# Second layer: one carried state with a correction, squares summed on VectorE, and the experts' up products issued a unit ahead

### Which function is being tuned?

```python
xn = layernorm(x)
# mixer: 64 heads of 8, state 128, sequence 256, hidden 256, inner 512
z, xBC, dt = split(xn @ in_proj_w * mup)
xBC = silu(causal_conv4(xBC) + conv_b)          # -> x (512), B (128), C (128)
dt = softplus(dt + dt_bias);  dA = exp(dt * -exp(A_log))
for t in range(256):                             # per head
    state = state * dA[t] + outer(dt[t] * x[t], B[t])
    y[t] = C[t] @ state + D * x[t]
mixer = (y * rsqrt(mean(y * y) + eps) * norm_w * silu(z)) @ out_proj_w
# experts: 16 of width 176, the 6 best by softmax score, weights cw
for e in range(16):
    moe += cw[:, e] * (silu(xn @ w_gate[e].T) * (xn @ w_up[e].T)) @ w_down[e].T
out = x + mixer + moe
```

### Which lines change?

- States: for blocks 1 to 3 the state now holds the own tokens alone; block 0's holds the first half alone. C of all 128 own tokens is multiplied with block 0's state in one more product, scaled by the decay from the start of the own half, and added to the rest. The old result is scaled by minus the decays within the block (for block 0 by zero), and subtracted. There are four scaled copies of x in place of seven, and the decays' products are smaller or other ones.
- Squares: VectorE adds ScalarE's squares over the four tiles, and TensorE sums the one tile that is left over partitions.
- Experts: the up product is split. u of a unit is issued a unit earlier, silu(u) waits for u alone, and the gate also waits for v. On VectorE gates stand earlier in the order: gate 2 ahead of the scalings, gate 3 ahead of the scan.
- Order at the start: u of units 1 and 2 and the turning of B and of the first half of x come ahead of waits for the last convolutions; the silu of C comes after the copies of x.

```diff
@@ -1698,17 +1700,17 @@
     def pe_decays(self, pe):
         nc, n = self.nc, NH1
         pe.wait_ge(self.heads_copied, 1)
-        first, own = self.ps_heads[:, 0:NSUB * n], self.ps_heads[:, NSUB * n:(2 * NSUB - 1) * n]
-        upto = self.a_upto[:].rearrange("p b h -> p (b h)")
-
-        nc.tensor.matmul(first, self.after, self.a_tok[:, 0].unsqueeze(1).to_broadcast([P, NSUB, n]), start=True, stop=False)
-        nc.tensor.matmul(first[:, n:], self.ones, upto, start=False, stop=True)
-        mm = nc.tensor.matmul(own, self.after, upto, start=True, stop=True)
+        first, own, full = (self.ps_heads[:, i * n:j * n] for i, j in ((0, 1), (1, NSUB), (NSUB, NSUB + 1)))
+
+        nc.tensor.matmul(first, self.after, self.a_tok[:, 0], start=True, stop=True)
+        nc.tensor.matmul(own, self.after, self.a_upto[:].rearrange("p b h -> p (b h)"), start=True, stop=True)
+        nc.tensor.matmul(full, self.before, self.a_tok[:, 1], start=True, stop=False)
+        mm = nc.tensor.matmul(full, self.ident, self.a_tok[:, 1], start=False, stop=True)
         mm.then_inc(self.summed, 1)
 
     def act_decays(self, act):
         act.wait_ge(self.summed, 1)
-        self.nc.scalar.activation(self.dec[:].rearrange("p b h -> p (b h)"), self.ps_heads[:, 0:(2 * NSUB - 1) * NH1], ACT.Exp).then_inc(self.exped, 1)
+        self.nc.scalar.activation(self.dec[:].rearrange("p b h -> p (b h)"), self.ps_heads[:, 0:(NSUB + 1) * NH1], ACT.Exp).then_inc(self.exped, 1)
 
...
@@ -1719,7 +1721,8 @@
 
     def dve_cp(self, dve):
         dve.wait_ge(self.cp_turned, 1)
-        self.nc.vector.tensor_copy(self.cp_tok[:], self.ps_heads[:, 0:NH1]).then_inc(self.cp_copied, 1)
+        dve.wait_ge(self.heads_copied, 1)
+        self.nc.vector.tensor_scalar(self.cp_tok[:], self.ps_heads[:, 0:NH1], self.minus[:], None, ALU.mult).then_inc(self.cp_copied, 1)
...
-    def pe_x(self, pe, t):
-        for c in range(NE1):
-            mm = self.nc.tensor.transpose(self.ps_x[t][:, c * P:(c + 1) * P], self.conv_x[c][:, t * P:(t + 1) * P], self.ident)
-        mm.then_inc(self.x_turned, 1)
+    def pe_x(self, pe, half):
+        for t in range(TT):
+            for c in range(half * NE1 // 2, (half + 1) * NE1 // 2):
+                mm = self.nc.tensor.transpose(self.ps_x[t][:, c * P:(c + 1) * P], self.conv_x[c][:, t * P:(t + 1) * P], self.ident)
+            if half == 1:
+                mm.then_inc(self.x_turned, 1)
...
@@ -1780,10 +1785,8 @@
             dve.wait_ge(self.turns.b_turned, 1)
             dve.wait_ge(self.turns.exped, 1)
             dve.wait_ge(self.xd_made, 2)
-        parts = [(0, b)] + ([(1, NSUB - 1 + b)] if b else [])
-        for t, n in parts:
-            op = self.nc.vector.tensor_tensor(self.xdec[:, n], self.xd[:, t], self.dec[:, n].unsqueeze(2).to_broadcast([P, NH1, P1]), ALU.mult)
-        op.then_inc(self.xdec_made, 1)
+        self.nc.vector.tensor_tensor(self.xdec[:, b], self.xd[:, 1 if b else 0], self.dec[:, b].unsqueeze(2).to_broadcast([P, NH1, P1]),
+                                     ALU.mult).then_inc(self.xdec_made, 1)
...
@@ -1820,12 +1823,9 @@
         pe.wait_ge(self.turns.x_copied, TT)
         pe.wait_ge(self.xdec_made, b + 1)
         wait_after(pe, self.s_kept, b - 1)
-        flat = lambda n, k: self.xdec[0:k, n].rearrange("p h q -> p (h q)")
-        mm = self.nc.tensor.matmul(ps, self.b_tok[:, 0], flat(b, P), start=True, stop=b == 0)
-        if b:
-            k = b * Q1
-            mm = self.nc.tensor.matmul(ps, self.b_tok[0:k, 1], flat(NSUB - 1 + b, k), start=False, stop=True)
-        mm.then_inc(self.s_made, 1)
+        k = b * Q1 if b else P
+        self.nc.tensor.matmul(ps, self.b_tok[0:k, 1 if b else 0], self.xdec[0:k, b].rearrange("p h q -> p (h q)"), start=True,
+                              stop=True).then_inc(self.s_made, 1)
...
@@ -1845,6 +1845,7 @@
             own = slice(P + b * Q1, P + (b + 1) * Q1)
             mm = self.nc.tensor.matmul(self.ps[0][self.rows(b)], self.ct[:, own], self.state[:, b], start=True, stop=True, tile_position=(0, b * Q1))
         mm.then_inc(self.o_made, 1)
+        self.nc.tensor.matmul(self.ps[2], self.ct[:, OWN], self.state[:, 0], start=True, stop=True).then_inc(self.o_made, 1)
...
@@ -1878,10 +1879,14 @@
         self.nc.vector.tensor_tensor(self.m, self.m, self.ps[0][:, 0:Q1].unsqueeze(1).to_broadcast([P, NH1, Q1]), ALU.mult).then_inc(self.m_made, 1)
 
     def dve_through(self, dve):
+        by_head = lambda ap: ap.rearrange("p (h q) -> p h q", q=P1)
         dve.wait_ge(self.turns.cp_copied, 1)
-        dve.wait_ge(self.o_made, 1)
-        self.nc.vector.tensor_tensor(self.through.rearrange("p (h q) -> p h q", q=P1), self.ps[0].rearrange("p (h q) -> p h q", q=P1),
-                                     self.cp_tok.unsqueeze(2).to_broadcast([P, NH1, P1]), ALU.mult).then_inc(self.o_scaled, 1)
+
+        for n, (out, ps, factor) in enumerate(((self.through, self.ps[0], self.cp_tok), (self.before, self.ps[2], self.dec[:, NSUB]))):
+            dve.wait_ge(self.o_made, n + 1)
+            self.nc.vector.tensor_tensor(by_head(out), by_head(ps), factor.unsqueeze(2).to_broadcast([P, NH1, P1]), ALU.mult).then_inc(self.o_parts, 1)
+        dve.wait_ge(self.o_parts, 2)
+        self.nc.vector.tensor_tensor(self.through, self.before, self.through, ALU.subtract).then_inc(self.o_scaled, 1)
...
@@ -1924,16 +1929,20 @@
         for s in steps:
             sp.dma_start(self.raw(s), self.io["x1_w"][s]).then_inc(self.ld[s], 16)
 
-    def pe_up(self, pe, s):
+    def pe_u(self, pe, s):
         pe.wait_ge(self.ld[s], 16)
 
         wait_after(pe, self.r_made, s - 1)
         for k in range(KH):
-            self.nc.tensor.matmul(self.ps_u[s % 2][:, 0:FP1], self.x_t[:, k, OWN], self.raw(s)[:, self.uv(0, k)], start=k == 0, stop=k == KH - 1)
+            mm = self.nc.tensor.matmul(self.ps_u[s % 2][:, 0:FP1], self.x_t[:, k, OWN], self.raw(s)[:, self.uv(0, k)], start=k == 0, stop=k == KH - 1)
+        mm.then_inc(self.u_made, 1)
+
+    def pe_v(self, pe, s):
+
         wait_after(pe, self.g_made, s)
         for k in range(KH):
             mm = self.nc.tensor.matmul(self.ps_v[:, 0:FP1], self.x_t[:, k, OWN], self.raw(s)[:, self.uv(1, k)], start=k == 0, stop=k == KH - 1)
-        mm.then_inc(self.uv_made, 1)
+        mm.then_inc(self.v_made, 1)
...
     def act_silu(self, act, s):
-        act.wait_ge(self.uv_made, s + 1)
+        act.wait_ge(self.u_made, s + 1)
         wait_after(act, self.g_made, s - 1)
         self.nc.scalar.activation(self.r[:, s % 2], self.ps_u[s % 2][:, 0:FP1], ACT.Silu).then_inc(self.r_made, 1)
...
@@ -1964,6 +1973,7 @@
 
     def dve_gate(self, dve, s):
         dve.wait_ge(self.r_made, s + 1)
+        dve.wait_ge(self.v_made, s + 1)
         wait_after(dve, self.turned, s - 1)
...
@@ -2004,10 +2015,12 @@
         for k in range(NE1):
             mm = self.nc.tensor.matmul(self.ps[:, 0:H], self.g[:, k], self.w[:, k], start=k == 0, stop=k == NE1 - 1)
         mm.then_inc(self.made, 1)
-        pe.wait_ge(self.squared, 1)
-        for k in range(NE1):
-            mm = self.nc.tensor.matmul(self.ps_sq[:, 0:1], self.y_t[:, k], self.ones[:, 0:1], start=k == 0, stop=k == NE1 - 1)
-        mm.then_inc(self.sq_sums, 1)
+        pe.wait_ge(self.sq_added, 1)
+        self.nc.tensor.matmul(self.ps_sq[:, 0:1], self.sq, self.ones[:, 0:1], start=True, stop=True).then_inc(self.sq_sums, 1)
+
+    def dve_add_squares(self, dve):
+        dve.wait_ge(self.squared, 1)
+        self.nc.vector.reduce_sum(self.sq, self.y_t[:].rearrange("p k t -> p t k"), axis=X).then_inc(self.sq_added, 1)
...
@@ -2030,7 +2043,8 @@
     x_t = sb("x_t", [P, KH, T])
 
     places = [([("padded", "i t", [6, KCONV - 1 + T], F32), ("acc", "i t", [6, T], F32)],
-               [("xdec", "b h q", [2 * NSUB - 1, NH1, P1], F32), ("through", "e", [E1], F32), ("y_in", "b l", [NSUB, P], F32)]),
+               [("xdec", "b h q", [NSUB, NH1, P1], F32), ("through", "e", [E1], F32), ("before", "e", [E1], F32), ("y_in", "b l", [NSUB, P], F32),
+                ("squares", "t", [P], F32)]),
...
@@ -2129,26 +2144,33 @@
             mixer.pe(pe, n)
 
         pe.wait_ge(router.shifted, 1)
+        experts.pe_u(pe, 1)
+        turns.pe_cp(pe, mixer.cps)
+        experts.pe_u(pe, 2)
+        pe.wait_ge(mixer.silued, 1)
+        pe.wait_ge(mixer.gate_took, 1)
+        turns.pe_b(pe)
         for s in range(1, STEPS):
             if s == END:
                 k["marks"][pe] = pe.mark_branch_hint_location()
             if s < experts.NS:
-                experts.pe_up(pe, s)
+                experts.pe_v(pe, s)
+            if s > 1 and s + 1 < experts.NS:
+                experts.pe_u(pe, s + 1)
             if s <= experts.NS:
                 experts.pe_turn(pe, s - 1)
             if s == 1:
-                turns.pe_cp(pe, mixer.cps)
-
-                pe.wait_ge(mixer.silued, len(mixer.convs))
-                pe.wait_ge(mixer.gate_took, 1)
-                turns.pe_b(pe)
-                for t in range(TT):
```

(76 more changed lines are left out.)

### What did one profiled run look like?

The page is one execution under the profiler, slowest core; times in us unless marked ns, Lnnn a source line. Parts: engine busy times, 40 slices in busy tenths (PEclk is TensorE's granted clock), DMA queues, the critical chain, the costliest instruction groups (busy, mean ns, idle before and its releaser), DMA issues.

```text
span 261.7 us, 5108 instructions; the slowest of 8 cores (260.9 to 261.7 us)
## 1 busy us (share of the span) xinstructions
PE 247.5 (95%) x1920; PEld 161.5 (62%) x1920; DVE 135.0 (52%) x454; ACT 130.0 (50%) x333; POOL 3.4 (1%) x15
## 2 busy tenths in 40 slices
PE   7899989999899989999999989999999879999995
PEld 6767668777567873644444455444776757457774
DVE  2337676676663794821630481253347988911231
ACT  2447788767666885532224421224349757323140
POOL 0000000000000000000000200000000000000000
PEclk9999999999999999999999999999999999999999
DMA  7999999910000036359999996999999460000000
GB/s 180 311 270 308 316 336 346 322 46 0 0 1 3 0 95 200 96 163 298 297 358 315 298 295 203 278 302 308 336 337 351 142 140 0 0 3 3 0 3 26
DMA packets 13796, 47.65 MB, mean 182 GB/s; under 512 B 1336, under 2 KB 6856, under 8 KB 12488
## 3 DMA queue, kind: packets, MB, share of 16 engines
q1 hardware_dynamic: 13480, 46.69, 57.6%
q10 hardware_dynamic: 288, 0.59, 1.0%
HBM read 47.11 MB, written 0.17 MB: 181 GB/s over the span
## 4 chain that ended last, share of the span: by engine, by line
PE 72%; DVE 15%; ACT 6%; issue 3%; DMA 2%; DVEq 0%; ACTq 0%
PE banks L1084 15%; PE banks L1110 7%; PE banks L537 4%; PE banks L1951 4%; PE banks L528 3%; PE banks L1932 3%; PE banks L1935 3%; PE banks L581 3%; ACT at_probs L595 2%; PE banks L1096 2%; PE banks L549 2%; DVE at_probs L618 2%; PE banks L559 2%; DVE l_conv_x L474 2%; DMA k_x_res<-in_x 2%
## 5 line engine op out<-in xcount | busy, mean ns | idle before, releaser
L1084 PE MATMUL banks<-k_raw,l_kv 128*32 128x512 f32 x384 | 43.7, 595 | 0.0
L595 ACT ACTIVATE at_probs<-at_probs,at_nb 128x256 f32<-128x256 f32 (+1 forms) x64 | 28.4, 445 | 13.5 <-DVE at_nb L618 13.3
L1180 DVE TENSOR_TENSOR x_x_g<-x_x_r,banks 128x256 f32<-128x256 f32 x24 | 10.0, 420 | 35.8 <-ACT x_x_r L1155 35.8
L1084 PEld LDWEIGHTS banks<-k_raw,l_kv 128*32 128x32 f32 x384 | 11.2, 109 | 23.8 <-issue 23.6
L1155 ACT ACTIVATE x_x_r<-banks 128x256 f32<-128x256 f32 x24 | 9.2, 385 | 29.7 <-PE banks L1084 29.7
L1110 PE MATMUL banks<-k_raw,x_x_g_t 128*32 128x256 f32 x384 | 22.9, 379 | 0.0
L618 DVE CUSTOM_DVE_ANT_0 at_probs<-banks,k_small 128x256 f32<-128x256 f32 (+1 forms) x64 | 19.0, 353 | 5.5 <-PE banks L551 5.3
L1110 PEld LDWEIGHTS banks<-k_raw,x_x_g_t 128*32 128x32 f32 x384 | 12.4, 110 | 13.1 <-issue 6.9
L1161 ACT ACTIVATE x_x_g_t<-banks 128x512 f32<-128x512 f32 x12 | 7.2, 597 | 18.7 <-PE banks L1096 18.7
L628 DVE TENSOR_SCALAR at_probs<-at_probs,at_ri 128x256 f32<-128x256 f32 (+1 forms) x64 | 16.1, 316 | 0.6
L528 PE MATMUL banks<-at_hn_t,at_weights 128*128 128x256 f32 x64 | 15.3, 382 | 0.6 <-DVE at_pt_b L634 0.6
(11 more groups left out here) (334 smaller groups left out, 452.7 us busy)
## 6 DMA issues: line engine op xcount, KB each, us to landing
k_raw<-in_x_w SPq DMA_DIRECT2D x32, 768.0 KB, 9.6
k_raw<-in_x_w SPq DMA_DIRECT2D x7, 1088.0 KB, 14.5
at_weights<-in_wq_tiles SPq DMA_DIRECT2D x4, 512.0 KB, 12.1
at_weights<-in_wo_tiles SPq DMA_DIRECT2D x4, 512.0 KB, 10.9
k_in_raw<-in_in_w SPq DMA_DIRECT2D x1, 1344.0 KB, 7.5
k_in_raw<-in_in_w SPq DMA_DIRECT2D x1, 1160.0 KB, 12.0
hi_x_raw<-in_x_w SPq DMA_DIRECT2D x1, 1088.0 KB, 14.7
hi_s_delta<-in_delta SPq DMA_DIRECT2D x1, 1024.0 KB, 9.4
```

Source lines behind the costliest of these rows:

```text
L595: op = self.nc.scalar.activation(p, p, ACT.Exp, scale=-1.0, bias=self.nb[:, u % 2, n:n + 1], accum_out=self.rs[:, u % 2, n:n + 1])
L1084: mm = self.nc.tensor.matmul(self.ps_uv[u % 2][rows, :], self.buf["x"][:, c, first:first + Q1], self.raw(s)[:, c * 2 * FS0:(c + 1) * 2 * FS0],
L1180: self.nc.vector.tensor_tensor(self.buf["g"][:, u % 2], self.buf["r"][:, u % 2], self.ps_uv[u % 2][:, FS0:2 * FS0], ALU.mult).then_inc(sel ...
```

### What were the times without the change?

| what | value |
|---|---|
| median of 3 runs | 263.2 us (262.78 to 298.06) |
| the profiled execution's own time | 263.59 us |
| its span on the slowest core | 261.7 us (cores: 260.9 to 261.7) |
| busy: PE, DVE, ACT, POOL | 247.5, 135.0, 130.0, 3.4 us |
| granted TensorE clock, mean per core | 0.999 to 1.0 |
| chain that ended last, by engine | PE 72%, DVE 15%, ACT 6% |

### What was expected?

TensorE was taken to set the end. Net removed work of 2.3 us plus filled waits of 2.3 us make 4.6, perhaps 0.2 more for a v product; 263.2 less 4.8 is 258.4 us, range 257.3 to 260.4.

### Faster or slower?

The kernel now needs 1.8% less time.

The changed kernel takes 258.5 us (median of 4 runs, 258.05 to 258.62) against 263.25 us before: a ratio of 0.9818, with a 95% interval of 0.9804 to 0.9833. That is 4.75 us less. One of the 4 runs of the kernel before took 298.06 us, in a slower state of the chip, and the ratio leaves it out. The span of the profiled execution's slowest core went from 261.7 to 256.7 us, and the granted TensorE clock stayed between 0.998 and 1.0 on all cores.

The account below looks back on a forecast made before the run.

Parts of the forecast that it names:

- TensorE sets the end: From the turning of B at 212.9 us to the last down product, work taken from TensorE's almost unbroken chain shortens the time.
- The terms of the removed work: On TensorE's chain: three state products removed, about 2.6 us; one full-width product added, about 0.9; squares' product gives 0.6.
- The net of 2.3 us: TensorE work off the chain: removed state products and squares less the added full-width product, 2.3 us.
- The two waits at the start: TensorE's waits for the first gate (1.43 us) and the convolutions' silu (0.84): nearly all of 2.3 us filled.
- A v product that waited for a gate behind the scan: On TensorE, perhaps 0.2 us more gained where a v product waited for a gate that now stands ahead of the scan.
- The sum: Whole kernel: 2.3 + 2.3 = 4.6 us, perhaps 0.2 more; 263.2 less 4.8 is 258.4 us.
- VectorE's additions stay hidden: Behind the through product, VectorE's two more operations of about 0.7 us stay hidden under 4.2 us of other TensorE work.
- The way to the other side: ScalarE's copies and gates come late, u and v wait for banks in five or six steps: 264.5 us; slower by over 2%: chance 0.04.

### Why was the prediction right?

The forecast was 258.4 us, and 258.5 were measured. The cause of the gain of 4.75 us is TensorE's chain at the end of the kernel: 2.40 us of products were taken from it, and 2.34 us of waits on it were filled or removed, 4.74 us in all by the rows of the traces. With only the new order (states and squares computed as before) the kernel took 260.44 us against 263.22, 2.78 us less; with only the cheaper states and squares in the old order it took 261.2 us, 2.02 us less. Neither part needs the other. The sum is 4.80 us, but both kernels lose one and the same wait of 0.30 us, so counted once it is 4.50. Each gain is known to about 0.4 us, and the parts add up within that.

- **TensorE sets the end, so work taken from it comes off the time.** It held. With the work removed alone, the chain lost 2.40 us of products and 0.30 us of a wait. The stretch from TensorE's last input-projection products to its last down product became 2.48 us shorter, and the measured gain was 2.02 us (1.66 to 2.45 by its interval of ratios, 0.9907 to 0.9937, of 263.22), somewhat less than the rows give. The same two waits as before (1.52 and 0.84 us in that trace) and no others were left on TensorE.
- **The terms of the removed work.** Three products of the states were put at 2.6 us and gave 2.58 (state products from 6.60 to 4.02 us). The squares were put at 0.6 and gave 0.67 (from 0.79 to 0.12). The new full-width product was put at 0.9, by the price of products that follow others of their kind. Its own piece took 1.05 us, but the up product behind it took 1.18 in place of 1.38, so it cost the chain 0.85. With the changed order and without this product, the up product in that place took 1.38 us. The net of 2.3 us stands at 2.40; that the price of 0.9 came so near is in part luck, as it knew nothing of the two opposite effects.
- **The two waits at the start, 1.43 and 0.84 us, are filled.** After the change one wait of 0.23 us is left there, so 2.04 of 2.27 us went. The forecast had 2.3 less a few tenths in words, but put the full 2.3 into its sum; the term was too large by 0.3. The first wait is filled by the up product issued a unit ahead, the second by the earlier turns and the down product: with the turns, the down product and the silu of C put back, TensorE waited 1.24 us for the last convolution and the kernel took 259.44 us, while the wait for the first gate stayed away.
- **A v product that waited for a gate behind the scan, perhaps 0.2 us.** It was 0.30 us, and it is gone. Either part of the change removes it: the order does with seven scalings ahead of the scan, and four scalings in place of seven do in the old order. Where the gates stand on VectorE matters with the new order: with gate 2 behind two scalings and gate 3 behind the scan, v of unit 3 waited 0.95 us and the kernel took 259.17 us. That loss is gate 2's; what the place of gate 3 is worth by itself was not shown.
- **The sum.** It was 4.8 us, and 4.75 us were measured (4.40 to 5.16 by the interval). The rows account for 2.40 + 2.04 + 0.30 = 4.74 us. The mechanism is the forecast one; that the total hit within 0.1 us is in part luck, as the waits were put 0.3 us too high and the removed work and the v product 0.1 too low each. The stretch on TensorE became 4.89 us shorter, and for the last 0.15 us no row was found.
- **VectorE's additions stay hidden.** They do. The scaled parts were joined at 241.65 us and read at 244.02; the sum of the squares was ready at 249.61 us and read at 251.97. The forecast priced two more operations of 0.7 us for the parts, which came so (0.69 us each), but no time for the sum of the squares, which took 1.05 us. The allowance was taken as 4.2 us of TensorE work between the last product of the states and the turning. In the chain after the change it is 4.00 us behind the new product (from 240.19 to 244.19), less by the 0.20 us that the up product lost.
- **The way to the other side.** The forecast's strongest way to a loss was that ScalarE's copies and the gates come late and u and v wait for banks in five or six steps, up to 264.5 us. It did not come. From 207 us to the end, TensorE has one wait, of 0.23 us, and it is for one of ScalarE's copies.

The Trainium skill, "TensorE: Matmul & The Clock Gate", section "LDWEIGHTS (loading the stationary operand)", says that a weight load takes as long as its columns need, whatever its rows; by its formula 128 columns take 128 / 1.2 = 107 ns, an estimate. The trace is near it for what was removed: six of the squares' eight instructions went and took 0.67 us with them, 112 ns each. The two that are left take 0.12 us in the chain, 60 ns each, and don't agree. Each of these instructions has one load and one column, so no run here shows which of the two the time goes to.

The Trainium skill, "TensorE: Matmul & The Clock Gate", section "Back-to-back issue gap", puts an isolated product of 512 columns at about 216 ns. The float32 products here took 0.86 us for a pair of instructions, 0.43 us each; the measurement decides, and it is the figure that the sum needs.

### What carries over to other kernels?

When one engine's chain is unbroken and has two or three waits at a known place, price both kinds of gain apart: removed work at the rate of the chain's rows, and waits by what independent work can be put there. They add up as long as no new wait comes and no wait is counted in both, and a timeline filtered for rows with idle time shows in a moment whether one did. An operation moved to a less busy engine is free when its result is ready before the reader comes: compare the two times in the trace, and put the short operations that the chain waits for ahead of long ones that it doesn't. When a product is added to a chain or taken out, look at the piece behind it too: here it changed by 0.20 us, which is nearly a quarter of what the product cost.

### What did the runs show of the hardware?

- Fewer contracted rows didn't make a float32 product shorter. After the change, products of 512 columns with 32, 64 and 96 rows took 640, 641 and 644 ns per instruction in the groups; those with 128 rows took 592 in the states, but 644 in the full-width product. What came before counts for more. In the chain, a pair took 0.86 us in most cases where its neighbour ahead used as many rows, and about 1.05 us where the number of rows or the place in the array had changed. One pair doesn't fit: 96 rows behind 128 took 0.86 us (592 ns per instruction) in the kernel before. The state products thus cost 4.02 us for 128 + 32 + 64 + 96 rows, and not the share that the rows would suggest.

The groups of TensorE by form in the kernel after show it:

```profile
L1827 PE MATMUL banks<-l_shared,l_b_tok 96*128 96x512 f32 x2 | 1.1, 644 | 0.0
L1848 PE MATMUL banks<-hi_s_delta,l_ct 128*128 128x512 f32 x2 | 1.1, 644 | 0.0
L1827 PE MATMUL banks<-l_shared,l_b_tok 64*128 64x512 f32 x2 | 1.1, 641 | 0.0
L1827 PE MATMUL banks<-l_shared,l_b_tok 32*128 32x512 f32 x2 | 1.1, 640 | 0.0
...
L1827 PE MATMUL banks<-l_shared,l_b_tok 128*128 128x512 f32 x2 | 1.0, 592 | 0.0
```

- VectorE's sum over four tiles took 1.05 us for 512 elements per partition, where its products of two tensors of the same size took 0.69 us; here it was hidden. The Trainium skill, "VectorE: DVE Perf Modes", section "Rules for kernel authors", calls this reduction the slowest operation of the engine. The trace agrees for the sum over tiles, but not for every reduction: at 256 elements per partition a reduction and a product of two tensors both took 0.42 us. The sum over tiles reads its elements 128 apart; no run here shows whether that is the reason. The two rows are of the timeline after the change:

```profile
204.85 0.42 DVE L202 TENSOR_TENSOR l_r_eq<-l_r_eq,k_small 128x256 f32<-128x256 f32 x1
...
205.76 0.42 DVE L204 TENSOR_REDUCE l_r_rank<-l_r_gt 128x16 f32<-128x256 f32 x1
```
